# Two 12-bit float32r parts per q and k and paired heads in the array's halves, in a Flamingo block with routed experts

## What was changed

q and k are split into two parts instead of three, the first rounded to float32r and the second the remainder, both held in 4 bytes. A product then has three pairs of parts by 16 = 48 rows, 50 with the two rows of the negated maximum. Of the four heads of a group, even ones lie in partitions 0 to 49 and odd ones in 64 to 113, so that the products of two heads address different halves of the array's rows. The order in a tile becomes S S A A S S A, values, A. The products over the last 66 keys (a column was added to make the count even) are gathered by two query tiles and two heads instead of one tile and four heads. In the prologue one subtraction replaces two subtractions and a copy, each part is stored with a DMA of its own, k and q are loaded with four DMAs instead of three, and the rows of ones are set by GpSimd instead of loaded.

```diff
-PARTS = 3 * DH * 2
+SP = S + 1
+PARTS = 3 * DH
+HALF = 64
+HEAD_CHUNKS = [(2 * p + side, c) for p in range(PG) for c in range(WIDE) for side in range(2)]
+STEP_CHUNKS = [(t, h, c) for t in range(QT) for h, c in HEAD_CHUNKS + [(HG, 0), (HG + 1, 0)][:t % 2 * 2]]
+def rows_of(h, count):
+    return slice(h % 2 * HALF, h % 2 * HALF + count)
...
-                act.activation(part(c, 0, n), full[:, 0:n], ACT.Copy).then_inc(part1_ready, 1)
+                act.activation(scores_of(part(c, 0, n)), full[:, 0:n], ACT.Copy).then_inc(part1_ready, 1)
...
-                dve.tensor_tensor(out=rest[:, 0:n], in0=full[:, 0:n], in1=part(c, 0, n),
-                                  op=ALU.subtract).then_inc(split_v, 1)
-                dve.tensor_copy(part(c, 1, n), rest[:, 0:n]).then_inc(split_v, 1)
-                dve.tensor_tensor(out=part(c, 2, n), in0=rest[:, 0:n], in1=part(c, 1, n),
+                dve.tensor_tensor(out=part(c, 1, n), in0=SPLIT[c % SPLIT_BUFS][0][:, 0:n], in1=part(c, 0, n),
                                   op=ALU.subtract).then_inc(split_v, 1)
...
             def row_max(s, t, h, c):
+                rows = rows_of(h, PARTS)
                 if h < HG:
-                    last = pe.matmul(bank, q_rows[s.g][0:PARTS, h, cols],
-                                     k_rows[s.g][0:PARTS, h, c * 512:(c + 1) * 512], start=True, stop=True)
+                    last = pe.matmul(bank, scores_of(q_rows[s.g][rows, h // 2, t * 128:(t + 1) * 128]),
+                                     scores_of(k_rows[s.g][rows, h // 2, c * 512:(c + 1) * 512]),
+                                     start=True, stop=True)
...
-                        pe.matmul(score_bank(s, j)[0:keys, :], k_rows[s.g][0:PARTS + 3, h, kt * 128:kt * 128 + keys],
-                                  q_rows[s.g][0:PARTS + 3, h, :], start=True, stop=True).then_inc(scores_ready, 1)
-                        next_chunks(1)
+                        rows = rows_of(h, PARTS + 2)
+                        pe.matmul(score_bank(s, j)[0:keys, :],
+                                  scores_of(k_rows[s.g][rows, h // 2, kt * 128:kt * 128 + keys]),
+                                  scores_of(q_rows[s.g][rows, h // 2, :]), start=True, stop=True).then_inc(scores_ready, 1)
+                        if h % 2:
+                            next_chunks(2 if h < HG - 1 else 1)
                     if kt:
                         times_v(s, kt - 1)
...
-                    next_chunks(TILE_CHUNKS[kt] - HG)
+                    next_chunks(1)
```

More of the change, by code:

```diff
@@ L24 @@
 from contextlib import ExitStack
-F32, BF16, U32, I32 = mybir.dt.float32, mybir.dt.bfloat16, mybir.dt.uint32, mybir.dt.int32
+F32, F32R, U32 = mybir.dt.float32, mybir.dt.float32r, mybir.dt.uint32
 ALU, ACT, AX = mybir.AluOpType, mybir.ActivationFunctionType, mybir.AxisListType
@@ L45 @@
 RING = 3
-KC = -(-S // 4)
-CHUNKS = [(c * KC, min(KC, S - c * KC)) for c in range(4)]
+SP = S + 1
+CHUNKS = [(0, 402), (402, 400), (802, 400), (1202, 400)]
 WIDE = S // 512
[L49 to L52, removed]
 LEAD = 1
-PARTS = 3 * DH * 2
+PARTS = 3 * DH
 LATE_LOADS = 10
 HM = 8
+PM = HM // 2
+PG = HG // 2
+HALF = 64
+REST = SP - WIDE * 512
+HEAD_CHUNKS = [(2 * p + side, c) for p in range(PG) for c in range(WIDE) for side in range(2)]
+STEP_CHUNKS = [(t, h, c) for t in range(QT) for h, c in HEAD_CHUNKS + [(HG, 0), (HG + 1, 0)][:t % 2 * 2]]
+ACH = len(STEP_CHUNKS)
+LAST_CHUNK = STEP_CHUNKS[-1]
 CH = C // 2
-K_WORDS, Q_WORDS, V_WORDS = HG * S // 2, HG * QB // 2, KT * HG * (DH + 1)
+K_WORDS, Q_WORDS, V_WORDS = PG * SP, PG * QB, KT * HG * (DH + 1)
 GROUP_WORDS = K_WORDS + Q_WORDS + V_WORDS
@@ L180, in wait, with run_steps, nth_chunk @@
         eng.wait_ge(sem, value)
-def run_steps(eng, step):
+def run_steps(step):
     for n in range(STEPS):
         step(Step(n))
+def nth_chunk(t, h, c):
+    return STEP_CHUNKS.index((t, h, c))
+def rows_of(h, count):
+    return slice(h % 2 * HALF, h % 2 * HALF + count)
 def row_max_chunks(n0):
@@ L194, in row_max_chunks @@
         if n0 + ahead < STEPS:
-            out += [(ahead, t, h, c) for h, c in TILE_CHUNK_KEYS]
+            out += [(ahead, *chunk) for chunk in STEP_CHUNKS if chunk[0] == t]
     return out
@@ L212, in dram @@
             return nc.dram_tensor(name, shape, dt, kind="Internal").ap()
+        region_at = -(-nc.sbuf_base // 32) * 32
         region = sb("region", [128, 3 * EX * 2 * D], F32)
@@ L218, in flamingo @@
             at = g * GROUP_WORDS
[L219 to L222, removed]
+            rows = nc.alloc_sbuf_tensor_at(f"rows{g}", [128, K_WORDS + Q_WORDS], F32, offset=region_at + 4 * at)
+            k_rows.append(rows[:, 0:K_WORDS].rearrange("p (a s) -> p a s", a=PG))
+            q_rows.append(rows[:, K_WORDS:K_WORDS + Q_WORDS].rearrange("p (a n) -> p a n", a=PG))
+            at += K_WORDS + Q_WORDS
             v_cols.append(region[:, at:at + V_WORDS].rearrange("p (k h d) -> p k h d", k=KT, h=HG))
@@ L267, in flamingo @@
         negmax = sb("negmax", [128, 2, HG * QT], F32)
-        neg_parts = sb("neg_parts", [HG * QT, 3, 128], BF16)
-        neg_rest = sb("neg_rest", [HG * QT, 128], F32)
+        neg_parts = sb("neg_parts", [HG * QT, 2, 128], F32)
         cand_space = sb("cand_space", [128, 1024], F32)
[L272 to L277, removed]
+        split_own = sb("split_own", [128, 2, 3 * QB], F32)
+        x2_flat, pv_flat = (b[:, :, :].rearrange("p a n -> p (a n)") for b in (x2, pv_raw))
+        SPLIT = [(buf[:, 0:QB], buf[:, QB:2 * QB], buf[:, 2 * QB:3 * QB])
                  for buf in (p_flat[:, 0:4 * QB], p_flat[:, 4 * QB:8 * QB], split_own[:, 0, :], split_own[:, 1, :])]
[L279 to L285, removed]
+        SPLIT += [(att_raw[:, 0, :], att_raw[:, 1, :], pv_flat[:, 0:QB]),
+                  (x2_flat[:, 0:QB], x2_flat[:, QB:2 * QB], cand_space[:, 0:QB])]
+        q_scr = [dram(f"q_scr{m}", [HM, 2, DH, T], F32) for m in range(2)]
+        k_scr = [dram(f"k_scr{m}", [HM, 2, DH, SP], F32) for m in range(2)]
         xn2_scr = dram("xn2_scr", [T - QB, D], F32)
@@ L380, in part, with scores_of @@
         def part(c, j, n):
-            return SPLIT[c % SPLIT_BUFS][2][:, 2 - j if PROJ[c][0] == "k" else j, 0:n]
-        NEG_DMAS, ATT_DMAS = 3 * 16, HG * 16
+            return SPLIT[c % SPLIT_BUFS][1 + j][:, 0:n]
+        def scores_of(x):
+            return x.bitcast(F32R)
+        NEG_DMAS, ATT_DMAS, ROW_DMAS = 4 * 16, HG * 16, 4 * 16
         def bank(s, name):
@@ L422, in _ @@
             sp.dma_start(ctx_sb[CH:CH + 1, 1, :], const["ones_row"]).then_inc(v_in, 16)
[L424 to L427, removed]
             def load_mlp():
@@ L443, in store @@
                 kind, m, c0, n = PROJ[c]
[L444 to L449, removed]
+                scr = (k_scr if kind == "k" else q_scr)[m]
@@ L451, in relay_k @@
+                sp.wait_ge(part1_ready, c + 1)
+                for j in range(2):
+                    if j and c in ON_VECTOR:
+                        sp.wait_ge(split_v, ON_VECTOR.index(c) + 1)
+                    elif j:
+                        sp.wait_ge(split_g, ON_GPSIMD.index(c) + 1)
+                    sp.dma_start(scr[:, j, :, c0:c0 + n], part(c, j, n)).then_inc(stored[c], 16)
             def relay_k(g):
-                m, h0 = g * HG // HM, g * HG % HM
+                m, p0 = g // 2, g % 2 * PG
@@ L454, in relay_k @@
                 for c in range(NPROJ):
                     if PROJ[c][:2] == ("k", m):
[L456 to L460, removed]
-            def load_q(s):
[L464 to L468, removed]
@@ L470, in put_neg @@
-            def put_neg(s):
[L472 to L475, removed]
+                        sp.wait_ge(stored[c], 32)
+                sp.wait_ge(k_ones, 2 * (g + 1))
+                for side in range(2):
+                    src = k_scr[m][side * PM + p0:side * PM + p0 + PG, :, :, :]
+                    row = side * HALF
+                    sp.dma_start(k_rows[g][row:row + DH, :, :],
+                                 src[:, 0, :, :].rearrange("a d n -> d a n")).then_inc(k_relaid[g], 16)
+                    sp.dma_start(k_rows[g][row + DH:row + 3 * DH, :, :],
+                                 src.rearrange("a j d n -> (j d) a n")).then_inc(k_relaid[g], 16)
@@ new lines, in load_q @@
+            def load_q(s):
+                m, p0 = s.g // 2, s.g % 2 * PG
+                for side in range(2):
+                    src = q_scr[m][side * PM + p0:side * PM + p0 + PG, :, :, bass.ds(s.block(scale=QB), QB)]
+                    row = side * HALF
+                    sp.dma_start(q_rows[s.g][row:row + 2 * DH, :, :],
+                                 src.rearrange("a j d n -> (j d) a n")).then_inc(q_loaded[s.g], 16)
+                    sp.dma_start(q_rows[s.g][row + 2 * DH:row + 3 * DH, :, :],
+                                 src[:, 0, :, :].rearrange("a d n -> d a n")).then_inc(q_loaded[s.g], 16)
@@ new lines, in put_neg @@
+            def put_neg(s):
+                for j in range(2):
```

(103 more changed lines are left out.)

31 lines of the change are left out of this document (10 added, 21 removed).

## The computation

```python
q = (x @ Wq + bq).reshape(B, N, NUM_HEADS, HEAD_DIM)      # x here is layernorm(x)
k = (y @ Wk + bk).reshape(B, M, NUM_HEADS, HEAD_DIM)
v = (y @ Wv + bv).reshape(B, M, NUM_HEADS, HEAD_DIM)
scores = jnp.einsum('bnhd,bmhd->bhnm', q, k) * scale
attn = jax.nn.softmax(scores, axis=-1)
out = jnp.einsum('bhnm,bmhd->bnhd', attn, v).reshape(B, N, IMAGE_DIM)
h = jax.nn.relu(out @ W1 + b1)
return h @ W2 + b2
...
x = x + jnp.tanh(g_xattn[0]) * _L0_xattn_ref(_layernorm(x, axis=-1), ctx_768, ...)
x = x + jnp.tanh(g_ffn[0]) * _L0_ffn_ref(_layernorm(x, axis=-1), ...)
```

## Baseline

| what | value |
|---|---|
| median of 3 runs | 876.91 us (875.33 to 879.22) |
| the profiled execution | 880.04 us, its span 878.2 us |
| TensorE busy | 787.3 us (90%) |
| VectorE busy | 626.0 us (71%) |
| ScalarE busy | 517.2 us (59%) |
| chain that ended last, by engine | TensorE 76%, VectorE 7%, DMA 6%, ScalarE 6% |
| chain, by line | values (L1209) 23%, S (L1232) 21%, A (L1153) 17% |

### Profiler output for the unedited kernel

One profiled execution on the slowest core, in us unless ns is written; L12 is line 12 of the kernel. 1 busy time (PEld: TensorE's weight loads), 2 busy tenths in 40 slices (PEclk: granted clock), 3 DMA queues, 4 the chain that ended last, 5 costly groups with the idle time before them and its releaser, 6 DMA issues.

```text
span 878.2 us, 11757 instructions
## 1 busy us (share of the span) xinstructions
PE 787.3 (90%) x4286; PEld 286.6 (33%) x4286; DVE 626.0 (71%) x1230; ACT 517.2 (59%) x1019; POOL 91.1 (10%) x91
## 2 busy tenths in 40 slices
PE   6687899999999999999999999999999999865940
PEld 4433223232233422232334232333343222444520
DVE  3478888888886588888856788888567878256410
ACT  3534577777775487777655777776566779330200
POOL 0034600000000000000000000000000000522761
PEclk8889699999999999999999999999999999997985
DMA  7798301010010020110100200101020340590235
GB/s 199 155 272 168 91 1 26 1 25 5 22 27 1 2 73 3 26 26 1 27 1 12 62 24 5 26 1 27 1 49 26 99 142 11 180 319 19 40 34 102
DMA packets 46405, 51.14 MB, mean 58 GB/s; under 512 B 8094, under 2 KB 43535, under 8 KB 45568
## 3 DMA queue, kind: packets, MB, share of 16 engines
q1 hardware_dynamic: 43516, 45.14, 19.7%
q0 software_dynamic: 2832, 5.25, 3.3%
HBM read 33.67 MB, written 16.24 MB: 57 GB/s over the span
## 4 chain that ended last, share of the span: by engine, by line
PE 76%; DVE 7%; DMA 6%; ACT 6%; issue 2%; SPq 1%; POOL 0%; POOLq 0%; ACTq 0%; DVEq 0%
PE ps_v L1209 23%; PE ps_s L1232 21%; PE ps_a L1153 17%; ACT region L777 3%; PE ps_m L1189 3%; PE ps_m L1183 3%; DVE cmax L881 2%; PE ps_s L1328 2%; DMA out<-x_in,token_slot 2%; PE ps_s L1116 2%; DMA q_scr<-cand_space 1%; PE ps_a L1157 1%; DMA bqk<-in_bqk 1%; PE ps_m L1179 1%; DVE xn L834 1%
## 5 line engine op out<-in xcount | busy, mean ns | idle before, releaser
L881 DVE TENSOR_REDUCE cmax<-ps_a 128x1 f32<-128x512 f32 x768 | 484.2, 682 | 114.0 <-PE ps_a L1153 113.5
L777 ACT ACTIVATE region<-ps_s 128x512 f32<-128x512 f32 (+1 forms) x807 | 420.4, 608 | 146.2 <-PE ps_s L1232 145.9
L1232 PE MATMUL ps_s<-region 99*128 99x512 bf16 (+1 forms) x807 | 306.2, 385 | 6.1 <-ACT region L777 5.0
L1153 PE MATMUL ps_a<-region 96*128 96x512 bf16 x768 | 294.6, 387 | 17.2 <-DMA region<-q_scr 9.9
L1209 PE MATMUL ps_v<-region 128*17 128x512 f32 (+1 forms) x1664 | 219.6, 600 | 0.7 <-ACT region L777 0.6
L1232 PEld LDWEIGHTS ps_s<-region 99*128 99x128 bf16 (+1 forms) x807 | 79.5, 99 | 228.5 <-ACT region L777 160.8
L1153 PEld LDWEIGHTS ps_a<-region 96*128 96x128 bf16 x768 | 76.0, 99 | 110.5 <-DVE cmax L881 49.3
L615 POOL DMA_INDIRECT token_slot<-cand_id_scr,place_slot x8 | 8.4, 1048 | 645.6 <-DVE place_slot L1032 643.4
L1209 PEld LDWEIGHTS ps_v<-region 128*17 128x17 f32 (+1 forms) x1664 | 27.6, 95 | 72.5 <-ACT region L777 66.3
L1104 PE MATMUL ps_s<-zeros 128*128 128x256 f32 x88 | 25.0, 446 | 14.5 <-DVE finalists L1021 13.3
L741 ACT ACTIVATE xn_t<-ps_m,b_sb 128x512 f32<-128x512 f32 x13 | 8.9, 687 | 37.0 <-PE ps_m L1183 37.0
(11 more groups left out here) (157 smaller groups left out, 465.5 us busy)
## 6 DMA issues: line engine op xcount, KB each, us to landing
region<-in_ew SPq DMA_DIRECT2D x10, 1024.0 KB, 11.5
region<-q_scr SPq DMA_DIRECT2D x16, 192.0 KB, 3.3
region<-k_scr SPq DMA_DIRECT2D x4, 600.4 KB, 7.5
x_in<-in_x SPq DMA_DIRECT2D x4, 512.0 KB, 9.8
region<-q_scr SPq DMA_DIRECT2D x16, 128.0 KB, 3.0
odd_sum<-zeros SPq DMA_DIRECT2D x1, 2048.0 KB, 10.6
att_raw<-pv_raw SPq DMA_DIRECT2D x64, 32.0 KB, 2.0
out<-x SPq DMA_DIRECT2D x4, 512.0 KB, 3.6
```

The costliest lines, as they stand in the source:

```text
L777: act.activation(probs[0:keys, (s.g * KT + kt) % 2, h, :], score_bank(s, j)[0:keys, :], ACT.Exp, scale=SCALE).then_inc(exp_done, 1)
L881: dve.reduce_max(into[:, h, t, c:c + 1], bank, AX.X).then_inc(a_free, 1)
L1153: last = pe.matmul(bank, q_rows[s.g][0:PARTS, h, cols], k_rows[s.g][0:PARTS, h, c * 512:(c + 1) * 512], start=True, stop=True)
L1232: pe.matmul(score_bank(s, j)[0:keys, :], k_rows[s.g][0:PARTS + 3, h, kt * 128:kt * 128 + keys], q_rows[s.g][0:PARTS + 3, h, :], start=True ...
```

## Expected

The prediction took TensorE to bound the attention, with VectorE close behind. Gains of 37 us (plain tiles), 23 us (MLP or router tiles) and 2 us (prologue) summed to 62 us, so 815 us, range 790 to 868.

## Timing with the edit

Slower: a run takes 1.8% more time than it did.

The changed kernel takes 894.19 us (median of 4 runs, 891.78 to 894.45) beside 877.81 us (875.33 to 879.22) for the kernel before, a ratio of 1.0184 with a 95% interval of 1.0153 to 1.0214: it is slower by about 16 us. The profiled execution took 894.26 us with a span of 892.5 us. Ratios in this document leave out executions that took over 1.5% longer than the fastest of the same kernel.

What follows compares the result with a forecast made beforehand.

Steps and rivals of the forecast that it cites:

- 37 us from plain tiles: Attention steps: some 160 of the 195 tiles with A products are plain and save 0.23 us each, 37 us.
- 23 from tiles with an MLP or router product: Attention steps: some 33 tiles carrying such a product stay with TensorE and keep some 0.7 us each, 23 us.
- 2 from the prologue: Prologue: the shorter split of q and k gives perhaps 2 us.
- one slot of a bfloat16 product: Key tile: eight products paired across array halves cost four slots of 0.23 us; TensorE needs 1.9 us per tile; called likely.
- the 0.5 us that would have made the kernel slower by itself: Rival, key tile: a float32r pair costs a 0.5 us record, tile 2.98 us, time near 908 us; chance of slower 0.14.
- A plain tile falls from 2.83 to about 2.6 us: Plain key tile: TensorE needs only 1.9 us, but VectorE's four unchanged maxima take 2.48 us and limit the gain.
- most of the 0.9 us is kept: Tiles with an MLP or router product: they stay with TensorE, so some 0.7 us of its saving remains.
- the 60 us forecast for them: Attention steps: the 37 us from plain tiles and 23 us from tiles with an MLP or router product.

## Afterwards

### Why the prediction was wrong

The forecast was 815 us from a sum of -62: 37 us from plain tiles, 23 from tiles with an MLP or router product, 2 from the prologue. The change measured +16 us, a ratio of 1.0184. A tile here is the distance from one block of values products to the next; between them lie four products S, whose exponentials ScalarE takes, and four products A, whose maxima VectorE takes, each stream with three banks.

**What held: paired products run side by side.** The forecast took it that two products in different halves of the array cost one slot of a bfloat16 product. In the changed kernel pairs begin 0.23 to 0.34 us apart, and with both heads put into the same half a tile took 3.05 us at full clock instead of 2.69. A pair of the float32r products doesn't cost the 0.5 us that would have made the kernel slower by itself.

**What failed first, and is the main cause: "A plain tile falls from 2.83 to about 2.6 us", because VectorE is next, and "most of the 0.9 us is kept" in tiles with an MLP product.** TensorE's freed time turned into a wait. Four S and four A lie between two values blocks, each stream has three banks, and the values block is 0.98 us in which TensorE supplies neither. So the fourth product waits for the reader of the first: by the A banks 0.98 + 0.53 (first product) + 0.75 (its maximum and the hand-off) + 0.43 (from the fourth product to the values) = 2.69 us, by the S banks, with the maxima out of the way, 2.63. A plain tile went from 2.84 to 2.69. With the maxima halved it was still 2.63, with maxima and exponentials halved 2.42, each the sum of the round trip while VectorE and ScalarE stood idle for a part of it; and moving the values one S earlier left it at 2.73, since any place leaves four products between two values blocks. An MLP product stands right behind the values and lengthens the same hole, so it is added in full: 4.77 became 4.66, where 0.7 us had been counted; with the values moved, so that the four products of such a tile no longer lay in one stretch, it was 4.22. The forecast compared engines by their busy time per tile, 2.48 us against 1.9, and left out the time to go round. It also gave every plain tile the same gain: five of the 13 tiles of a plain step, those with the narrow products and around them, gained 0.2 us together, so that the step gained 1.14 us.

The Trainium skill, "TensorEngine Tiling (Array Packing)", section "PSUM Bottleneck", says that tiling speeds up TensorE but not the emptying of PSUM, which may become the bound after a fourfold speedup. This trace agrees in kind: the way round three banks bounds the tile at 2.69 us, while the engines that empty them work 2.48 and 2.06 us of it.

**What was left out: the clock.** The sum took TensorE at full speed, as it was throughout the steps before. In the changed kernel some 48 us of the steps, from 150 us on, ran at half clock, 1.2 instead of 2.4 GHz. A plain tile wholly at half clock took 4.14 instead of 2.69 us (measured where 16 products of zeros ahead of the A products had moved a low stretch into the first tiles), 0.35 us for each us; at that price the stretches cost about 17 us (an estimate), and the router steps alone grew by 2.5 to 4.0 us each. What lets the clock fall is shown only in part. In the same steps it held at 1.00 with the bfloat16 products of 96 and 99 rows, and with a product of 128 rows of zeros added to each tile it held from 161 us on (its tiles were also longer, 3.16 us); so the float32r products of 48 and 50 rows have a part in it. They are not enough: the changed kernel ran most of its plain steps with them at 1.00, and with all products in one half of the array the clock stayed at half for 420 us though TensorE never paused, and was 1.00 in a later stretch of the same products. Whether their rows or their type matter, and why it fell in the router steps, stays open. From the first to the last values block the losses to the clock and the gain of the shorter tiles nearly cancel, +1.9 us.

The Trainium skill, "TensorE: Matmul & The Clock Gate", section "What's actually happening", says that the gate is set by how busy TensorE has been. Busy by the records, this case differs: 130.00 us busy of 130 at a granted 0.50.

**The prologue: +12.0 us where -2 was counted.** The first rows of q land 2.6 us later. The stretch of A products and projections takes 51.7 instead of 45.7 us, of which the longer time at half clock (about 20 instead of 9 us) is some 3.5 us at 0.33 us per us, the price that the run with products of zeros ahead of the A products gave; the rest of it wasn't settled. The end takes 11.9 instead of 7.0 us: eight DMA issues in a row on one queue and a last store of 6.7 instead of 3.4 us, ahead of the first exponential. Of these only the clock was put to a test, and 16 full products ahead of the A products didn't hold it up; the DMAs' part is read from the chain alone. From first exponential to first values 1.4 us came back.

Together, by the trace: 12.0 in the prologue, 1.9 in the steps and 0.4 in the tail are the 14.3 us of the span. That the kernel got slower at all is the prologue's 12.0 us, and what is missing against the forecast is mainly in the steps: of the 60 us forecast for them, about 45 did not come, for which the round trip of the plain and MLP tiles is the cause shown, and about 17 were given back to the clock (both estimates by the price above).

### What to carry to other kernels

When an engine is relieved, compare the tile not only with the next engine's busy time but with the round trip through its buffers: here, with three banks and four products between two blocks that supply none, the tile was that block plus product, reader, hand-off and product, while each engine that reads stood idle for a part of it. Halving the readers' work one after the other tells a round trip from a throughput in two runs.

A change to the products' rows and type can change the clock that is granted: the steps here went from 1.00 throughout to 48 us at half clock. Look at the clock line in the stages that were bound by TensorE, and count the prologue's DMA issues when one store becomes two: here the prologue alone lost 12 us.

### What the runs showed of the hardware

A float32r product of 48 or 50 rows and 512 columns cost 0.26 us at full clock where all products lay in one half of the array, beside 0.23 for bfloat16 of 96 or 99 rows, with a weight load of 0.19 instead of 0.10 us. Two of them in different halves start within 0.01 us of each other.

TensorE was busy in 130.00 of 130 us at a granted clock of 0.50, with 48- and 50-row products in one half of the array, and in 79.52 of 80 us at 1.00 in a later stretch of the same products. A 128-row float32 product of 256 columns between such products had no other product begin beside it for 0.63 us.
